# Codes of the last routing: from ScalarE in one buffer to VectorE in two, and another spread of the dense steps

## The edit

The hot rows are compared once per half, straight into the code buffer, with the expert as the innermost axis (before: pair innermost, in a buffer of their own). The codes are made from them in place by VectorE, nine scalings per half; ScalarE makes none. The code buffer is doubled, one for each half, so the second half waits for no table before its codes. `whole1` becomes fp32, the compare reads fp32 iota values. TensorE signals the table after each half of its pairs. The 17 spread dense steps follow `shares(i) = i + min(i, NS)`, where NS is 40: the first 40 places weigh twice as much as the last 11.

```diff
-    whole1 = work_e("whole1", [P, HB * TOP1], BF16)
+    whole1 = work_e("whole1", [P, HB * TOP1])
-    hot = work_e("hot", [P, NS, HB * TOP1], BF16)
-    code = work_e("code", [P, HB * TOP1, 2, NS], BF16)
+    code = work_e("code", [P, 2, 2, HB * TOP1, NS], BF16)
...
+    def shares(i):
+
+        return i + min(i, NS)
...
-            want = FIRST + (NB * GD - FIRST - LAST) * (i + LAND) // (NS + AHEAD)
+            want = FIRST + (NB * GD - FIRST - LAST) * shares(i + LAND) // shares(NS + AHEAD)
...
-        def q_codes(h):
-            act.wait_ge(q_key.sem, q_key.at(h, "hot1"))
-            if h > 0:
-                act.wait_ge(q_tab.sem, q_tab.at(h - 1, "tab"))
-            act.activation(code[:, :, 1, :], hot[:, :, :].rearrange("p e n -> p n e"), ACT.Copy, scale=spare[:, 1:2]
-                           ).then_inc(q_code.step("t"), 1)
-            for j in range(HB):
-                n = slice(j * TOP1, (j + 1) * TOP1)
-                act.activation(code[:, n, 0, :], hot[:, :, n].rearrange("p e n -> p n e"), ACT.Copy,
-                               scale=float(h * HB + j + 1)).then_inc(q_code.step(f"n{j}"), 1)
...
-            for v, name in enumerate(("hot0", "hot1")):
-                half = slice(v * HALF, (v + 1) * HALF)
-                dve.tensor_tensor(hot[:, :, half], spread_to(whole1[:, half].unsqueeze(1), NS, HALF),
-                                  irep[:, first:first + NS, 0:HALF], ALU.is_equal).then_inc(q_key.step(name), 1)
+            dve.tensor_tensor(code[:, h, 1, :, :], spread_to(whole1[:, :].unsqueeze(2), pairs, NS),
+                              spread_to(iota_row[:, first:first + NS].unsqueeze(1), pairs, NS), ALU.is_equal
+                              ).then_inc(q_key.step("hot"), 1)
+
+        def q_codes(h):
+            mine(q_key, h, "hot")
+            for j in range(HB):
+                n = slice(j * TOP1, (j + 1) * TOP1)
+                dve.tensor_scalar(code[:, h, 0, n, :], code[:, h, 1, n, :], float(h * HB + j + 1), None, ALU.mult
+                                  ).then_inc(q_key.step(f"n{j}"), 1)
+            mine(q_key, h, f"n{HB - 1}")
+            dve.tensor_scalar(code[:, h, 1, :, :], code[:, h, 1, :, :], spare[:, 1:2], None, ALU.mult
+                              ).then_inc(q_key.step("t"), 1)
...
         def q_tables(h):
-            pe.wait_ge(q_code.sem, q_code.at(h, f"n{HB - 1}"))
-            n = HALF
-            for j in range(HB * TOP1):
-                if j % n == 0:
-                    pe.wait_ge(q_hotp.sem, q_hotp.at(h, f"hotp{j // n}"))
-                mm = pe.matmul(tab1, hotp1[:, :, j], code[:, j, :, :], start=h == 0 and j == 0,
-                               stop=h == 1 and j == HB * TOP1 - 1, skip_group_check=True)
-            mm.then_inc(q_tab.step("tab"), 1)
+            pe.wait_ge(q_key.sem, q_key.at(h, "t"))
+            for j in range(HOTS):
+                pe.wait_ge(q_hotp.sem, q_hotp.at(h, f"hotp{j}"))
+                for n in range(j * HALF, (j + 1) * HALF):
+                    mm = pe.matmul(tab1, hotp1[:, :, n], code[:, h, :, n, :], start=h == 0 and n == 0,
+                                   stop=h == 1 and n == HB * TOP1 - 1, skip_group_check=True)
+                mm.then_inc(q_tab.step(f"tab{j}"), 1)
```

More of the change, by code:

```diff
@@ L507, in build @@
     q_pos = Steps(a_sc, "pos", 2)
-    q_key = Steps(b_mask, " ".join(["key", *("k" + j for j in tiles8), "part whole place hot0 hot1"]), 2)
+    q_key = Steps(b_mask, " ".join(["key", *("k" + j for j in tiles8), "part whole place hot", *("n" + j for j in tiles8), "t"]), 2)
     q_val = Steps(f_stat, "valid", 2)
     q_hotp = Steps(w1_lo, " ".join(f"hotp{j}" for j in range(HOTS)), 2)
-    q_code = Steps(a_v, " ".join(["t", *("n" + j for j in tiles8)]), 2)
-    q_tab = Steps(c_o, "tab", 2)
+    q_tab = Steps(c_o, " ".join(f"tab{j}" for j in range(HOTS)), 2)
     q_idx = Steps(b_stat, "none less more idx")
@@ L1137, in _ @@
                 q_scale(i)
-            elif what == "codes":
-                q_codes(i)
             elif what == "sturn":
@@ L1615, in q_keys @@
             if h > 0:
-                mine(q_key, h - 1, "hot1")
+                mine(q_key, h - 1, "t")
             dve.tensor_tensor(key1[:, :, :], spread_to(ebase[:, :].unsqueeze(1), HB, NS), pos_p[h][:, :, ND:E1], ALU.subtract
@@ L1634, in q_keys @@
                                      op0=ALU.mult, op1=ALU.subtract).then_inc(q_key.step("place"), 1)
-            if h > 0:
-                mine(q_code, h - 1, f"n{HB - 1}")
             first = CHOSEN // CODE + 1
-            for v, name in enumerate(("hot0", "hot1")):
-                half = slice(v * HALF, (v + 1) * HALF)
-                dve.tensor_tensor(hot[:, :, half], spread_to(whole1[:, half].unsqueeze(1), NS, HALF),
-                                  irep[:, first:first + NS, 0:HALF], ALU.is_equal).then_inc(q_key.step(name), 1)
+            dve.tensor_tensor(code[:, h, 1, :, :], spread_to(whole1[:, :].unsqueeze(2), pairs, NS),
[10 more added lines that the diff above has]
+                              ).then_inc(q_key.step("t"), 1)
         def q_places(hj):
             h, j = hj // HOTS, hj % HOTS
+            if h > 0:
+                dve.wait_ge(q_tab.sem, q_tab.at(h - 1, f"tab{j}"))
             if j == 0:
                 mine(q_key, h, "place")
-                if h > 0:
-                    dve.wait_ge(q_tab.sem, q_tab.at(h - 1, "tab"))
-                else:
+                if h == 0:
                     for u in range(4):
@@ L1730, in _ @@
                 q_keys(i)
+            elif what == "codes":
+                q_codes(i)
             elif what == "hotp":
```

## The program it belongs to

```python
scores = sigmoid(x_flat @ w_gate)                 # (2048, 64)
_, topk_idx = top_k(scores, TOPK)                 # TOPK = 6
w = take_along_axis(scores, topk_idx, axis=-1)
w = w / w.sum(-1, keepdims=True)
flat_e = topk_idx.reshape(-1)
oh = one_hot(flat_e, E)
pos = take_along_axis(cumsum(oh, axis=0), flat_e[:, None], axis=1)[:, 0] - 1
valid = pos < CAP                                 # CAP = 128
x_disp = zeros((E, CAP, C)).at[flat_e, pos].set(x_flat[token_ids], mode='drop')
up = einsum('ecd,edh->ech', x_disp, w_up)
h_r = silu(up[..., :H]) * up[..., H:]
out_r = einsum('ech,ehd->ecd', h_r, w_down)
# each token sums its valid rows by w, and the shared expert is added
```

## Where the time went without the edit

| before | value |
|---|---|
| median of 3 runs | 697.06 us |
| profiled execution, its own time | 699.41 us |
| span of the profile | 697.7 us |
| PE busy (share of the span) | 559.9 us (80%) |
| DVE busy | 414.0 us (59%) |
| ACT busy | 297.1 us (43%) |
| POOL busy | 224.8 us (32%) |
| mean granted clock of TensorE | 0.909 |

### Its profile

The page is one execution under the profiler, slowest core; times in us unless marked ns, Lnnn a source line. Parts: engine busy times, 40 slices in busy tenths (PEclk is TensorE's granted clock), DMA queues, the critical chain, the costliest instruction groups (busy, mean ns, idle before and its releaser), DMA issues.

```text
span 697.7 us, 10967 instructions
## 1 busy us (share of the span) xinstructions
PE 559.9 (80%) x2894; PEld 456.3 (65%) x2896; DVE 414.0 (59%) x970; ACT 297.1 (43%) x619; POOL 224.8 (32%) x211
## 2 busy tenths in 40 slices
PE   4898677369999999999970687882499999988993
PEld 3787366247888888888850465751378788766772
DVE  2456688757777777777746888793303244333346
ACT  3343355226656666566540476448601222112110
POOL 1113002013344444444336000000006188888640
PEclk9999999558999999999995699896679999999997
DMA  9100498722111111111109900200225266656578
GB/s 278 40 0 0 166 375 280 257 83 82 53 45 50 50 45 57 46 51 50 46 3 327 305 1 1 92 30 19 78 52 151 55 116 120 122 113 114 88 151 271
DMA packets 57169, 74.32 MB, mean 107 GB/s; under 512 B 8622, under 2 KB 42224, under 8 KB 57137
## 3 DMA queue, kind: packets, MB, share of 16 engines
q1 hardware_dynamic: 45168, 52.42, 23.8%
q0 software_dynamic: 11424, 21.12, 14.2%
q10 hardware_dynamic: 544, 0.39, 0.2%
HBM read 52.83 MB, written 21.99 MB: 107 GB/s over the span
## 4 chain that ended last, share of the span: by engine, by line
PE 61%; DVE 15%; ACT 7%; issue 7%; DMA 6%; POOL 3%; DVEq 1%; SPq 0%; ACTq 0%; POOLq 0%
PE bank L1927 10%; PE bank L156 8%; PE bank L158 8%; PE bank L157 8%; PE bank L2041 5%; PE bank L1918 2%; DMA rows<-in_ctx 2%; PE bank L1949 2%; PE bank L1784 2%; PE bank L2076 2%; DMA acc_rows<-ys,idx 2%; POOL xg L879 2%; ACT code L1104 2%; PE bank L1779 1%; ACT code L1100 1%
## 5 line engine op out<-in xcount | busy, mean ns | idle before, releaser
L1465 DVE TENSOR_TENSOR wsp_w_lo<-W,wsp_w_hi 128x1024 fp32r<-128x1024 f32 x78 | 95.5, 1225 | 47.8 <-ACT wsp_w_hi L1022 39.2
L879 POOL DMA_INDIRECT xg<-x_rows,idx x40 | 41.0, 1025 | 153.6 <-DVE idx L1668 141.7
L847 POOL DMA_INDIRECT xg<-xn_rows,stage_g x39 | 41.1, 1054 | 128.4 <-issue 81.2
L1022 ACT ACTIVATE wsp_w_hi<-W 128x1024 fp32r x78 | 78.7, 1067 | 4.2 <-DVE rt_left L1379 4.2
L889 POOL DMA_INDIRECT acc_rows<-ys,idx x40 | 63.6, 1590 | 36.1 <-DVE ys L1708 18.4
L1927 PE MATMUL bank<-W,hTc 128*128 x312 | 73.8, 379 | 1.3 <-DVE ys L1446 1.3
L156 PE MATMUL bank<-wsp_w_hi,xTc_hi 128*128 128x512 f32 x156 | 72.6, 466 | 2.7 <-DVE xTc_lo L1453 2.7
L1927 PEld LDWEIGHTS bank<-W,hTc 128*128 128x128 f32 x312 | 58.9, 189 | 11.0 <-issue 1.9
L158 PE MATMUL bank<-wsp_w_hi,xTc_lo 128*128 128x512 f32 x156 | 62.1, 398 | 0.0
L157 PE MATMUL bank<-wsp_w_lo,xTc_hi 128*128 128x512 f32 x156 | 61.5, 394 | 0.0
L852 POOL DMA_INDIRECT y_rows<-ys,stage_s x39 | 50.5, 1295 | 25.5 <-DVE ys L1446 15.1
(11 more groups left out here) (274 smaller groups left out, 1253.5 us busy)
## 6 DMA issues: line engine op xcount, KB each, us to landing
W<-in_L_ffn_w SPq DMA_DIRECT2D x24, 512.0 KB, 8.8
wrep<-wt_rows SPq DMA_DIRECT2D x96, 64.0 KB, 2.4
acc_rows<-zeros SPq DMA_DIRECT2D x2, 2176.0 KB, 11.7
yin<-y_rows SPq DMA_DIRECT2D x4, 1024.0 KB, 9.0
fin<-acc_rows SPq DMA_DIRECT2D x8, 512.0 KB, 5.6
xn_rows<-rows SPq DMA_DIRECT2D x16, 128.0 KB, 3.4
wdn<-in_L_ffn_w_down SPq DMA_DIRECT2D x1, 2048.0 KB, 17.1
x_rows<-xn SPq DMA_DIRECT2D x16, 128.0 KB, 1.7
```

The source lines that it names most:

```text
L847: pool.indirect_dma_start(xg[:, u, :], None, xn_rows, bass.IndirectOffsetOnAxis(stage_g[:, u, :].bitcast(U32), 0)).then_inc(e_xg[u], 16)
L879: pool.indirect_dma_start(xg1[:, i % NX, :], None, x3_rows, bass.IndirectOffsetOnAxis(idx1[:, i:i + 1].bitcast(U32), 0)).then_inc(s_got[i ...
L1022: act.activation(wsp[n][0][:, u, :], part, ACT.Copy).then_inc(e_whi[n].step("hi"), 1)
L1465: dve.tensor_tensor(wsp[n][1][:, u, :], part, wsp[n][0][:, u, :].bitcast(F32), ALU.subtract).then_inc(e_wlo[n].step("lo"), 1)
```

## Measured

Run time went down by 3.7%.

The changed kernel takes 671.65 us (median of 4 runs, 670.12 to 672.49) against 696.56 us for the kernel before (median of 4 runs, 695.23 to 700.45): a ratio of 0.9631, 95% interval 0.9589 to 0.9674, so 24.9 us less by the medians. The profiled spans are 670.7 and 697.7 us.

The account below looks back on a forecast made before the run. The prediction saw a serial chain of waits through ScalarE up to the row indices, then TensorE and GpSimd about equally loaded. It summed 697 - 17 (indices) - 3 (spread) = 677, rounded to 678 us, range 668 to 688 us.

Parts of the forecast that it names:

- about 21 us of ScalarE off the chain, 3 to 5 us per half added on VectorE: Between routing masks and row indices: about 21.0 us of ScalarE codes removed; VectorE gains a 2.2 us compare and nine scalings.
- TensorE's delayed dense steps must still run, so the indices come 15 to 19 us earlier: Before the row indices: dense steps the codes had delayed remain, so not all the gap closes; indices 15 to 19 us earlier.
- the new spread gives 2 to 4 us: Where GpSimd gathers and scatters: more dense steps there fill part of TensorE's 3 us idle, 2 to 4 us in all.
- The way to no gain: Behind the indices: denser early places delay sparse steps, late scatters expose sum loads, VectorE takes full ScalarE time; about 698 us.

## Afterwards

### Why the prediction was right, and what it mis-sized

**The main cause.** The gain is the shortening of two serial sets of codes that stood between the masks and the row indices. In the kernel before, the scalings of one half took 10.5 us on ScalarE, and the copy of the turned weights, for which TensorE waits, stood behind them on that engine. With the change they are short and wait for no table; the second table ends at 498.21 us of the trace in place of 522.93 us, and the kernel goes from 696.56 to 671.65 us. Of the 24.4 us that the trace shows up to there, 20.0 lie at the two copies, where the codes had stood, and 4.4 in the same matmuls run at a higher clock. With the old even spread of the dense steps the new codes alone keep it at 673.4 us, so the codes and their buffers carry nearly all of it.

**What shortened them: the layout, not the engine.** The old hot rows lay with the pairs innermost, and ScalarE read them across, expert by expert, in steps of 96 bytes (48 bf16 pairs): 1920 elements took 5070 ns, 2.64 ns each. With the experts innermost the same engine read the same count in order in 1896 ns, 0.99 ns each, and the kernel with the scalings on ScalarE in that layout took 674.26 us. With two buffers and the scalings on ScalarE in the old layout it took 691.22 us; between these two runs stand the layout and, at 1.75 us by the medians, the spread of the dense steps. Whether the step of the read or the shorter runs of the write made the old order slow was not tried. VectorE does the same scaling in 720 ns, but the move to it is worth 2.6 us by the medians, which the intervals do not resolve. The Trainium skill, "SBUF — State Buffer", in the section "Door 1: The DMA port swizzle", notes that accesses which stay in one 16-byte line run at full rate and that each one that crosses to a new line pays. At a step of 96 bytes every element read here crossed, and this case's trace agrees in direction, with 2.64 against 0.99 ns; no run here shows that the lines are the reason. The Trainium skill, "ScalarE: Activation LUTs", in its rules for kernel authors, puts plain multiplies on VectorE, up to about three times as fast in bf16; the trace agrees with 720 against 1896 ns for 1920 elements.

**The second buffer needs the short codes.** Put alone into the old kernel it took 697.11 to 691.22 us, 5.9 us. Taken away from the new one it left 682.55 us in place of 671.65 us, 10.9 us. With long codes on ScalarE the second half's codes start later anyway, behind other work of that engine; with short ones VectorE stood 6.5 us before its second compare for nothing but the first table. A part of the 10.9 us is clock: TensorE waited again, and the first down step behind the wait took 6.9 us in place of 3.8.

**Step "about 21 us of ScalarE off the chain, 3 to 5 us per half added on VectorE": right, the addition a little too large.** The compare took 2.15 us for the 2.2 us estimated from a shorter one. The nine scalings took 1.9 us per half in the chain, just under the estimate of 2 to 4 us. With the 1.3 us of the old compares off, VectorE gained 2.7 us per half.

**Step "TensorE's delayed dense steps must still run, so the indices come 15 to 19 us earlier": mis-sized.** They came 24.7 us earlier, for two reasons. The forecast kept back 2 to 6 of the 21 us for VectorE's new work and the dense steps. But the two copies of the turned weights came 20.0 us earlier between them: VectorE's codes run beside other work, the first set beside ScalarE's scaling of the gates and the second beside TensorE's up step and first table, so only about 1 us was given back. And the dense steps do run, but faster. In the old kernel TensorE was busy 0.17 of 12 us and 0.55 of 11 us in the two waits, and what followed each ran at a granted clock of 0.51 and 0.50, that is 1.2 GHz: the first down step took 7.42 us. In the new kernel the second wait is gone, the clock stays at 1.00, and it takes 3.84 us. The forecast had no term for the clock; the stretch from the copy that opens the second half to the table's end gave 4.4 us by it. The run that only put useless matmuls into the old kernel's two waits shows that the clock is a cost of its own: 688.57 us in place of 697.11 us.

**Step "the new spread gives 2 to 4 us": too large, if anything.** With the even spread put back the kernel took 673.4 us in place of 671.65 us, which the intervals do not tell apart; from the first gather to the end the traces differ by 1.2 us.

**The way to no gain did not come.** Indices that come 24.7 us earlier moved the last scatter from 675.8 to 650.2 us, so GpSimd's stage and TensorE's dense work moved as one block. The total of 671.65 us lies 6 us below the 678 us forecast, because the indices came 7.7 us earlier than the 17 us in its sum, 4.4 of them by the clock, while the spread gave back less than its 3 us.

### What to carry to other kernels

Before work is moved off a slow engine, divide its time by its elements: 2.64 ns for one bf16 element was a matter of the order in memory, and the producer could write the other order at no more than 0.9 us per half. A long wait of TensorE in front of dense work cost twice here, once as the wait and once in the clock of what follows; when a wait is closed, price the work behind it at the full clock. Where a wait of 3.0 us stayed, in front of the third up step, the step still ran at 0.58. A second buffer is worth what is left to overlap: measure it together with the producer that it frees.

### What the runs showed that was not expected

One small stretch ran at either clock without any change to it. The eight matmuls that count the second half's places took 3.58 us in the trace of the kernel before and 3.54 us in that of the changed kernel, at a granted clock of 0.50 and 0.52. In five of the six other traces they took 1.89 us, at 1.00. The wait before them, on VectorE's mask, is 1.83 or 1.84 us in all eight traces, so what sets the clock there stays open. With ScalarE's codes on the chain, about 1.7 us of difference passes on to all that follows. In the changed kernel the first copy hangs on VectorE instead: it came at 475.39 us with the slow matmuls, and at 475.35 us with the fast ones when the even spread was put back. So the 9.5 us gained at the first copy would be nearer 8 us between two traces with fast matmuls, and VectorE's codes would give back nearer 3 us than 1. Differences of that size between two traces were not read as effects here.
